# Attention with a mixture of experts: the side work of a group dealt out to its twelve steps anew

### What does this kernel compute?

```python
def reference(x, Wq, bq, Wkv, bkv, Wo, bo, w1s, w2s, w3s, W1, W2, W3, Wg):   # x: 8 x 512 x 128
    def attn(x):                                  # 16 heads of 64
        q = rope(heads(x @ Wq + bq)); k, v = split(x @ Wkv + bkv); k = rope(heads(k))
        scores = einsum('bhqd,bhkd->bhqk', q, k) / sqrt(64)
        probs = softmax(where(causal, scores, -inf))
        return merge(einsum('bhqk,bhkd->bhqd', probs, v)) @ Wo + bo
    def geglu(x, w1, w2, w3):
        return gelu(x @ w1) * (x @ w2) @ w3
    def ffn(x):                                   # shared expert, and the best of 8 by argmax
        idx = argmax(x @ Wg)
        final = sum(where(idx == e, geglu(x, W1[e], W2[e], W3[e]), 0) for e in range(8))
        return geglu(x, w1s, w2s, w3s) + final
    x = x + attn(layernorm(x))
    return x + ffn(layernorm(x))
```

### What does the change do?

The table of slots is changed, nothing of the arithmetic. QA goes from step 4 to step 0, KA and KB from 5 and 6 to 4 and 5, QB from 8 to 6, LNT and LG from 8 to 7, WO from 7 to 8, so that its first half goes from step 6 to step 7. The readers on ScalarE and VectorE move with their chunks, and the order in which the chunks take the two banks follows: it was OT0, OT1, (BACK or LN2), QA, KA, KB, WO, (LNT or LG), QB, V01, V23 and becomes QA, OT0, OT1, (BACK or LN2), KA, KB, QB, (LNT or LG), WO, V01, V23. Two waits of the first group are placed for the new order.

```diff
-SLOT_OF = {OT0: 1, OT1: 2, BACK: 3, LN2: 3, QA: 4, KA: 5, KB: 6, WO: 7, LNT: 8, LG: 8, QB: 8, V01: 9, V23: 10}
+SLOT_OF = {QA: 0, OT0: 1, OT1: 2, BACK: 3, LN2: 3, KA: 4, KB: 5, QB: 6, LNT: 7, LG: 7, WO: 8, V01: 9, V23: 10}
...
                 if kind in (KA, KB, QA, QB):
                     if g == 0:
                         pe.wait_ge(wsplit, 4)
+                        if kind == QA:
+                            pe.wait_ge(kbd, 4)
...
                 elif kind in (OT0, OT1):
-                    if g == 0:
+                    if g == 0 and kind == OT0:
                         pe.wait_ge(qmul, 4)
```

### Where does the old version spend its time?

One profiled execution on the slowest core, in us unless ns is written; L12 is line 12 of the kernel. 1 busy time (PEld: TensorE's weight loads), 2 busy tenths in 40 slices (PEclk: granted clock), 3 DMA queues, 4 the chain that ended last, 5 costly groups with the idle time before them and its releaser, 6 DMA issues. The chain is left out here.

```text
span 961.5 us, 25889 instructions
## 1 busy us (share of the span) xinstructions
PE 848.9 (88%) x8697; PEld 650.1 (68%) x8697; DVE 788.3 (82%) x2143; ACT 731.5 (76%) x1926; POOL 758.8 (79%) x464
## 2 busy tenths in 40 slices
PE   3688999998899989989998999899996789999995
PEld 1466766776677767667666767677674567788884
DVE  4898889889989988998899899888996687666663
ACT  3688888889889888888998888889894456544442
POOL 3699889988997998899889889988899087255554
PEclk9899999999999999999999999999998799999998
DMA  8333433353343335433433332343463223233330
GB/s 276 67 67 68 114 82 73 87 120 79 76 98 76 75 85 126 92 68 81 95 67 69 93 82 63 79 116 80 113 193 146 66 66 104 72 40 42 45 45 7
DMA packets 75008, 84.03 MB, mean 87 GB/s; under 512 B 13312, under 2 KB 61440, under 8 KB 74624
## 3 DMA queue, kind: packets, MB, share of 16 engines
q1 hardware_dynamic: 68240, 78.16, 33.3%
q0 software_dynamic: 6640, 4.22, 3.2%
HBM read 18.39 MB, written 11.70 MB: 31 GB/s over the span
## 5 line engine op out<-in xcount | busy, mean ns | idle before, releaser
L569 ACT ACTIVATE probs<-masked,negmax 128x128 f32<-128x128 f32 (+3 forms) x512 | 286.8, 562 | 44.6 <-DVE negmax L736 40.8
L736 DVE CUSTOM_DVE_ANT_0 masked<-ps_s,causal,exp_down 128x128 f32<-128x128 f32 (+3 forms) x512 | 268.4, 543 | 18.8 <-PE ps_s L995 18.2
L744 DVE TENSOR_TENSOR pt_lo<-ps_pt,pt_hi 128x384 f16<-128x384 f32 (+1 forms) x384 | 229.7, 598 | 51.4 <-ACT pt_hi L578 50.2
L578 ACT CAST pt_hi<-ps_pt 128x384 f16<-128x384 f32 (+1 forms) x384 | 194.8, 507 | 21.4 <-PE ps_pt L1004 19.6
L1018 PEld LDWEIGHTS ps_o<-v_parts,pt_hi 128*128 128x128 f16 x2560 | 144.0, 98 | 98.4 <-DVE pt_lo L744 32.0
L995 PE MATMUL ps_s<-stack 128*128 128x128 f16 (+3 forms) x1024 | 203.3, 301 | 5.0 <-DMA stack<-halves 4.8
L1004 PE MATMUL ps_pt<-ident,probs 128*128 128x128 f32 x1280 | 203.0, 273 | 0.0
L1018 PE MATMUL ps_o<-v_parts,pt_hi 128*128 128x64 f16 x2560 | 163.7, 193 | 28.4 <-DVE pt_lo L744 24.5
L1004 PEld LDWEIGHTS ps_pt<-ident,probs 128*128 128x128 f32 x1280 | 160.1, 141 | 38.1 <-ACT probs L569 1.5
L415 POOL TENSOR_TENSOR prod<-k_half,rope 128x1024 f32<-128x1024 f32 x64 | 149.8, 2363 | 21.7 <-ACT k_half L542 12.3
L1018 PE MATMUL ps_o<-v_parts,pt_lo 128*128 128x64 f16 x1280 | 152.4, 193 | 0.0
(11 more groups left out here) (188 smaller groups left out, 1898.0 us busy)
## 6 DMA issues: line engine op xcount, KB each, us to landing
stack<-halves SPq DMA_DIRECT2D x512, 96.0 KB, 2.2
we_raw<-w_experts_dram SPq DMA_DIRECT2D x8, 768.0 KB, 6.5
routed<-zero_row SPq DMA_DIRECT2D x13, 193.5 KB, 3.0
rows<-routed SPq DMA_DIRECT2D x39, 64.5 KB, 1.8
xn<-xn_t SPq DMA_DIRECT2D x9, 256.0 KB, 2.7
xt_all<-xt SPq DMA_DIRECT2D x9, 256.0 KB, 2.7
rope<-rope_dram SPq DMA_DIRECT2D x1, 2048.0 KB, 9.6
xt_raw<-xt_all SPq DMA_DIRECT2D x8, 256.0 KB, 3.1
```

Source lines behind the costliest of these rows:

```text
L569: last = nc.scalar.activation(probs[u][:, cols], masked[u][:, cols], ACT.Exp, bias=negmax[:, par, i, h:h + 1], scale=-1.0, accum_out=rowsu ...
L578: nc.scalar.copy(pt_hi[u][:, :, :].rearrange("p k q -> p (k q)"), ps_pt[:, j % 2, 0:len(UNITS[u]) * P]).then_inc(pthi, 1)
L736: last = nc.vector.tensor_tensor_reduce(out=masked[u][:, cols], in0=ps_s[:, j % 2, cols], in1=causal[:, SEQ - P * (i + 1):], scale=exp_dow ...
L744: nc.vector.tensor_tensor(pt_lo[u][:, :, :].rearrange("p k q -> p (k q)"), ps_pt[:, j % 2, 0:len(UNITS[u]) * P], pt_hi[u][:, :, :].rearran ...
```

### What were the times without the change?

| engine | busy us | share of the span |
|---|---|---|
| TensorE matmul (PE) | 848.9 | 88% |
| VectorE (DVE) | 788.3 | 82% |
| GpSimd (POOL) | 758.8 | 79% |
| ScalarE (ACT) | 731.5 | 76% |
| TensorE weight load (PEld) | 650.1 | 68% |

### What was predicted before the run?

No single engine is full; a step lasts as long as the slowest of TensorE, ScalarE and VectorE or the low-half round. Gains of 7.5 and 5.5 us, less some 4 us for ScalarE, take 963.9 to 955 us, range 945 to 965.

### Faster or slower?

Run time went down by 1.6%.

The changed kernel takes 948.54 us (median of 4 runs, 947.93 to 948.81); the kernel before, on the same chip in the same rounds, 964.34 us. The ratio is 0.984, with a 95% interval of 0.983 to 0.985: 15.8 us less. The forecast was 955 us, between 945 and 965.

A forecast was written before the change was run, and what follows sets the result against it.

The forecast's parts named there:

- its term for ScalarE: ScalarE has little idle time from step 9 to step 2, so it should hold back some 4 us of the gain.
- The pair of steps 0 and 6: Filling idle step 0 and unloading double step 6: 3.75 to 3.5 us a group, 7.5 us over about 30 groups.
- The strongest way to the other side: ScalarE's q bias in step 0: each group loses 0.69 us, regains 0.55 us in step 6; about 968 us; slower 0.18.
- The norm groups: Step 9 waits of 11.0 us go; half returns as the output product waits for QB's product; 5.5 us gained.

### Why was the prediction right in direction and range, and wrong in its term for ScalarE?

The prediction said 955 us, between 945 and 965, and faster with a chance of 0.70; the kernel went from 964.34 to 948.54 us. That the time lies in the range is in part luck. What the prediction said of steps 0 to 6 was wrong: 7.5 us less 4 us for ScalarE were forecast as gain, and 1.8 us were lost. Over half of the gain, 8.0 us in steps 10 and 11, came from a place that it didn't name.

The main cause of the gain is the place of QB's product and of the norm's readers in VectorE's order, with the banks that hang on them. With QB, the norm chunks and the output product moved as in the change, and QA and the key projections left where they were, the kernel took 942.13 us against 964.53 us. With QA and the key projections moved alone it took 961.93 us.

**The pair of steps 0 and 6.** The prediction expected step 0 with QA at 1.75 us and step 6 with one chunk at 1.75 us, 7.5 us of gain in all. In a plain group (the first or fourth of a sequence, without norm chunks) they came out better, at 1.57 us each; in the second group of a sequence step 6 stayed at 2.18 us, as VectorE's statistics for the norm made it late there and TensorE waited 0.43 us for the low half. Over the first 31 groups the pair gained 12.7 us.

**ScalarE's share.** This is the term that failed. The prediction held back "some 4 us" for ScalarE, without a sum; steps 2 and 3 grew by 16.3 us. The q bias lands where ScalarE has no idle time, so its 0.58 us go into the next steps in full. With an instruction of that form added on ScalarE in step 0 of the kernel before, and no chunk moved, these steps grew by 15.5 us and the kernel went from 964.28 to 978.71 us. All that the pair gained was lost again: steps 0 to 6 together cost 1.8 us more. The strongest way to the other side, which the prediction named, was this mechanism, with 0.69 us a group lost and 0.55 us regained (its own lengths of step 6, 2.22 and 1.75 us, give 0.47 us). In a plain group step 6 gave back 0.64 us and steps 0 to 3 cost 0.58 us, near enough an even trade; the kernel came out faster for other reasons.

**The norm groups.** The prediction said that the values' projection waits in step 9 because VectorE reads the norm and the logits behind QB's product, 11.0 us, and that half comes back as a wait of the output product for QB's product: 5.5 us net. The mechanism holds: with these reads put ahead of QB's product in the kernel before, and nothing else changed, the time fell from 963.66 to 955.38 us. The size was off: the 11.0 us of waits went, with 5.1 us of waits for the accumulation, 7.4 us came back in step 7 as foreseen, and steps 7 to 9 gained 8.4 us.

**What it missed.** Step 11 of the plain groups fell from 2.07 to 1.65 us, 7.2 us in all. QB's product of 1.28 us in step 8 made the row maxima of step 9 late, these the exponentials, these ScalarE's copies of the projected values, and TensorE waited for the copies in step 11. With one VectorE instruction added in step 8 of the changed kernel in the first and last group of a sequence (0.68 us in the last, mostly 1.13 us in the first), and no bank touched, step 11 went back to 2.17 us in the last and 2.30 us in the first, and the kernel to 958.5 us, against 963.66 us for the kernel before. The prediction looked at each step's own waits and not at what a long instruction does to the other engines three steps on.

The Trainium skill, in "Perfetto Trace Analysis", section "Identifying the Most-Contended Engine", tells the reader to take the engine with the highest occupancy as the one to work on first; its section "Optimization Strategy" adds that this engine may change over time. The trace agrees with the second: ScalarE is the least busy of the four engines over the whole span (76% before, 77% after), and from step 11 to step 3 it is the one without a gap (busy for 8.58 of the 8.59 us from 297.37 to 305.96 us in the changed kernel, VectorE for 7.96, TensorE for 7.82).

What stays open: how much of the 6.4 us by which the whole change is behind the run that left QA in its old place (948.54 against 942.13 us, each against its own runs of before a ratio of 0.984 and 0.977) is ScalarE's unbroken stretch, and how much the second group's step 6, which had nothing to give back. The lengths of the steps say 2.9 us in steps 0 to 6 and 3.1 us in 7 to 9, of which 2.3 us are in step 7 of the third groups (2.81 against 2.48 us). Nor was the output product moved by itself, so its own share of the gain in steps 7 to 9 is not known.

### What carries over to other kernels?

When several engines hand work on in short steps, spread the side work by the engine that has no gap in that stretch, and count the reader of a chunk as well as the matmuls: a step that is empty on TensorE may be full on ScalarE. Put long readers of PSUM behind the short ones that others wait for, and ask what a long instruction delays some steps on. The length of every step, read from one instruction that occurs once in each, before and after, shows where a change gains and where it loses, which the engines' busy times (here equal within 5 us) don't.

### What was not expected of the hardware?

An instruction can be recorded as longer while its engine moves on at the same pace. The exponential over 512 columns in ScalarE's step 3 takes 0.72 us before (310.15, the next at 310.77) and 0.79 us after (304.71, the next at 305.33): 0.62 us from start to start both times. Over 30 groups the means are 0.73 and 0.79 us. ScalarE has no gap there in either kernel, so that isn't the reason, and the cause stays open. What the instruction costs ScalarE here is the distance to the next one, not its recorded length.

```profile
310.15 0.72 ACT L569 ACTIVATE probs<-masked,negmax 128x512 f32<-128x512 f32 x1
310.77 0.19 ACT L569 ACTIVATION_READ_ACCUMULATOR probs<-masked,negmax 128x1 f32 x1
```

```profile
304.71 0.79 ACT L569 ACTIVATE probs<-masked,negmax 128x512 f32<-128x512 f32 x1
305.33 0.25 ACT L569 ACTIVATION_READ_ACCUMULATOR probs<-masked,negmax 128x1 f32 x1
```

VectorE shows a longer record that does cost time. The sum of two tables that was added to step 8 of the changed kernel, the same shape each time, took 0.68 us in the last group of a sequence and 1.13 us in most first ones, and the next instruction started 0.60 and 1.06 us after it. In the slow cases GpSimd was turning a key projection throughout; whether that is the cause was not tried.
